# State scan of an RWKV layer: the outer products and the read-out products move from GpSimd to VectorE

**Trace summary.** One profiled execution on the slowest core, in us unless ns is written; L12 is line 12 of the kernel. 1 busy time (PEld: TensorE's weight loads), 2 busy tenths in 40 slices (PEclk: granted clock), 3 DMA queues, 4 the chain that ended last, 5 costly groups with the idle time before them and its releaser, 6 DMA issues. The chain is left out here.

```text
span 6090.6 us, 63799 instructions
## 1 busy us (share of the span) xinstructions
PE 3566.7 (59%) x20010; PEld 2310.4 (38%) x20012; DVE 3148.8 (52%) x10041; ACT 1166.3 (19%) x3167; POOL 595.7 (10%) x372
## 2 busy tenths in 40 slices
PE   3640110110113884996778868356799495768997
PEld 1220000000001454885477835134445262444665
DVE  1219999999995472113255648655300103744452
ACT  1100000000001350221200028422111010322441
POOL 0001211211210002002042200000000202000000
PEclk7875555555556796998866669567698696889998
DMA  1020101101100003443000000000000232000000
GB/s 59 32 77 17 33 17 33 33 18 32 33 18 20 11 2 155 172 177 117 0 7 7 0 12 3 17 6 5 2 35 0 80 109 44 2 13 1 1 1 29
DMA packets 233710, 217.78 MB, mean 36 GB/s; under 512 B 179144, under 2 KB 213530, under 8 KB 228955
## 3 DMA queue, kind: packets, MB, share of 16 engines
q1 hardware_dynamic: 219226, 114.86, 6.8%
q0 software_dynamic: 14208, 99.63, 4.6%
HBM read 171.45 MB, written 42.99 MB: 35 GB/s over the span
## 5 line engine op out<-in xcount | busy, mean ns | idle before, releaser
L3499 PE MATMUL psum<-L0s_read,L0s_pick 128*32 128x512 f32 x256 | 148.1, 744 | 1337.0 <-POOL L0s_read L3477 1337.0
L3499 PEld LDWEIGHTS psum<-L0s_read,L0s_pick 128*32 128x32 f32 x256 | 32.5, 133 | 1452.5 <-issue 1452.5
L3531 DVE TENSOR_TENSOR L0s_t<-L0s_hist,L0s_jin 128x64 f32<-128x64 f32 x1024 | 314.3, 307 | 90.1 <-POOL L0s_add L3468 27.5
L3532 DVE TENSOR_TENSOR L0s_t<-L0s_hist,L0s_jin 128x64 f32<-128x64 f32 x1024 | 318.0, 311 | 0.0
L3511 ACT ACTIVATE L0s_out<-psum 32x512 f32<-32x512 f32 x32 | 18.8, 586 | 1507.7 <-PE psum L3499 1507.7
L2609 PE MATMUL psum<-L0f_xc,L0f_w 128*128 128x256 f32 x1344 | 300.6, 382 | 8.7 <-DMA L0f_w<-in_L_ffn_experts,L0f_experts 8.7
L3538 DVE TENSOR_TENSOR L0s_t<-L0s_jin,L0s_ts 128x64 f32<-128x64 f32 x1024 | 293.8, 287 | 0.0
L3540 DVE TENSOR_TENSOR L0s_hist<-L0s_t 128x64 f32<-128x64 f32 x1024 | 256.9, 251 | 35.2
L3536 DVE TENSOR_TENSOR L0s_t<-L0s_t,L0s_add 128x64 f32<-128x64 f32 x1024 | 274.4, 268 | 0.0
L2609 PEld LDWEIGHTS psum<-L0f_xc,L0f_w 128*128 128x128 f32 x1344 | 255.4, 192 | 43.3 <-issue 9.0
L2651 DVE TENSOR_TENSOR L0f_inner_h<-psum,L0f_gated 128x256 f32<-128x256 f32 x168 | 71.3, 424 | 365.9 <-ACT L0f_gated L2629 365.8
(11 more groups left out here) (813 smaller groups left out, 7697.5 us busy)
## 6 DMA issues: line engine op xcount, KB each, us to landing
L2f_w<-in_L_ffn_eW POOLq DMA_DIRECT2D x16, 1024.0 KB, 8.6
L0s_jin<-L0a_rows_decay SPq DMA_DIRECT2D x64, 128.0 KB, 2.9
L0s_jin<-L0a_rows_akn SPq DMA_DIRECT2D x64, 128.0 KB, 3.2
L0s_jin<-L0a_rows_kn SPq DMA_DIRECT2D x64, 128.0 KB, 3.4
L0s_jin<-L0a_rows_v SPq DMA_DIRECT2D x64, 128.0 KB, 3.3
L0f_slot_rows<-L0f_slots_zero SPq DMA_DIRECT2D x6, 1024.0 KB, 8.7
L0f_x<-L0f_slot_rows SPq DMA_DIRECT2D x24, 256.0 KB, 9.4
L0f_out_rows<-L0f_y SPq DMA_DIRECT2D x24, 256.0 KB, 9.6
```

The lines of the kernel that those rows point to most:

```text
L3499: mm = pe.matmul(k.ps[half][:BH, :], pick[:], read[:, ts(half, HALF), c, :], start=c == 0, stop=c == KD - 1)
L3531: dve.tensor_tensor(t_a[:], prev, row(1), ALU.mult).then_inc(step, 1)
L3532: dve.tensor_tensor(t_b[:], prev, row(0), ALU.mult).then_inc(step, 1)
```

**Starting point.**

| | us |
|---|---|
| median of 3 runs | 6098.27 |
| lowest and highest | 6091.33, 6100.05 |
| the profiled execution, its own time | 6092.37 |
| its span in the profile | 6090.6 |

**Computes.**

```python
def step(wkv, x):                      # wkv: [b, h, j, k], j and k of 16
    d, a, knt, rk, vt, rt = x
    tmp = jnp.einsum('bhj,bhjk->bhk', a * knt, wkv)
    wkv = d[..., None] * wkv - knt[..., None] * tmp[:, :, None, :] + vt[..., None] * rk[:, :, None, :]
    return (wkv, jnp.einsum('bhij,bhj->bhi', wkv, rt))
wkv0 = jnp.zeros((B, H, N, N), queries.dtype)
_, out_t = jax.lax.scan(step, wkv0, xs)          # 1024 steps
```

**Change tried.** VectorE makes both kinds of products itself: the four `add` instructions of a chunk just before its 64 steps, the four `read` instructions just after them. GpSimd has no work left in the scan. ScalarE now waits for the stores of all earlier chunks, not of all but the last, before it writes `out`. The shapes and access patterns of the products are as they were.

```diff
--- before.py
+++ after.py
@@ -3455,38 +3455,6 @@
                     store(NSC // 2 - 1, u)
                 stored.wait(sp, 16 * NSC)
 
-            @block.gpsimd
-            def _(pool):
-                add_ready.start(pool)
-                read_ready.start(pool)
-
-                def make_add(i, u):
-                    n = i * 2 + u
-                    landed[u].wait(pool, (i + 1) * 16 * LOADS)
-                    hist_ready.wait(pool, n - 1)
-                    for c in range(KD):
-                        a = pool.tensor_tensor(add[:, u, :, c, :], jin[:, u, 3].rearrange("p j t -> p t j"),
-                                               kin[:, u, 0, c, :].unsqueeze(2).broadcast_to([P, SC, D]), ALU.mult)
-                    a.then_inc(add_ready.sem, 1)
-
-                def make_read(i, u):
-                    n = i * 2 + u
-                    hist_ready.wait(pool, n + 1)
-                    sum_ready.wait(pool, n * NH)
-                    for c in range(KD):
-                        a = pool.tensor_tensor(read[:, :, c, :], hist[:, u, :, c, :], kin[:, u, 1, c, :].unsqueeze(2).broadcast_to([P, SC, D]), ALU.mult)
-                    a.then_inc(read_ready.sem, 1)
-
-                make_add(0, 0)
-                with pool.Fori(0, NSC // 2 - 1) as i:
-                    make_add(i, 1)
-                    make_read(i, 0)
-                    make_add(i + 1, 0)
-                    make_read(i, 1)
-                make_add(NSC // 2 - 1, 1)
-                make_read(NSC // 2 - 1, 0)
-                make_read(NSC // 2 - 1, 1)
-
             @block.tensor
             def _(pe):
                 sum_ready.start(pe)
@@ -3505,14 +3473,28 @@
                 with act.Fori(0, NSC // 2) as i:
                     for u in range(2):
                         n = i * 2 + u
-                        stored.wait(act, (n - 1) * 16)
+                        stored.wait(act, n * 16)
                         for half in range(NH):
                             sum_ready.wait(act, n * NH + half + 1)
                             act.activation(out[:, u, :, ts(half, HALF)], k.ps[half][:BH, :].rearrange("s (t j) -> s j t", j=D), ACT.Copy).then_inc(out_ready.sem, 1)
 
             @block.vector
             def _(dve):
-                hist_ready.start(dve)
+                for x in (hist_ready, add_ready, read_ready):
+                    x.start(dve)
+
+                def make_add(u):
+                    for c in range(KD):
+                        a = dve.tensor_tensor(add[:, u, :, c, :], jin[:, u, 3].rearrange("p j t -> p t j"),
+                                              kin[:, u, 0, c, :].unsqueeze(2).broadcast_to([P, SC, D]), ALU.mult)
+                    a.then_inc(add_ready.sem, 1)
+
+                def make_read(n, u):
+                    hist_ready.wait(dve, n + 1)
+                    sum_ready.wait(dve, n * NH)
+                    for c in range(KD):
+                        a = dve.tensor_tensor(read[:, :, c, :], hist[:, u, :, c, :], kin[:, u, 1, c, :].unsqueeze(2).broadcast_to([P, SC, D]), ALU.mult)
+                    a.then_inc(read_ready.sem, 1)
                 dve.memset(state0, 0.0).then_inc(step, 1)
                 dve.wait_ge(step, 1)
                 with dve.Fori(0, NSC // 2) as i:
@@ -3520,8 +3502,8 @@
                         n = i * 2 + u
                         dve.sem_clear(step)
                         landed[u].wait(dve, (i + 1) * 16 * LOADS)
+                        make_add(u)
                         add_ready.wait(dve, n + 1)
-                        read_ready.wait(dve, n - 1)
                         done = 0
                         for t in range(SC):
                             prev = hist[:, u, t - 1] if t else hist[:, 1 - u, SC - 1]
@@ -3542,6 +3524,7 @@
                             done += 6
                         dve.wait_ge(step, done)
                         dve.sem_inc(hist_ready.sem, 1)
+                        make_read(n, u)
 
 
 def rwkv(k):
```

**Effect.** The edit saved 1.1% of the run time.

| | before | after |
|---|---|---|
| median of 4 runs, us | 6096.91 | 6030.26 |
| lowest and highest, us | 6091.33, 6100.05 | 6023.79, 6035.49 |
| ratio after/before, 95% interval | | 0.9891 [0.9874, 0.9908] |
| span of the profiled execution, us | 6090.6 | 6033.6 |

A forecast was written before the change was run, and what follows sets the result against it. VectorE's serial chain of 64 steps per chunk was taken to set the stage's time. Saving 229 us, adding 201 us and regaining some 8 us by back-to-back issue gave about 35 us less: 6063 us, between 6015 and 6092.

The forecast's parts named there:

- the main cause: VectorE's scan steps: instructions started beside a GpSimd product lose some 13.5 us per chunk, about 211 us, which the change removes.
- What was put on VectorE in exchange: VectorE's chain per chunk: four read and four add products, 4.8 and 7.3 us; with waits 12.6 us, 201 us in all.
- back-to-back issue: VectorE's added products: issuing them back to back should give some 8 us back.
- 6.4 us of waits: VectorE's chain: waits that come with the added products, estimated at 0.4 us per chunk.
- the 6025 us: Added products on VectorE: if the stride costs nothing, a chunk pays 10 us and the time is near 6025 us.
- The step that failed: Between chunks of the scan: gaps of about 1.9 us per chunk, 28 us in all, not counted among the savings.
- The ends: Scan's ends: the change removes GpSimd's 9.9 us ahead of the first step and 7.7 us behind the last.
- loads, sums and stores would stay hidden: Beside the scan: loads, sums and stores still have most of a chunk to hide in.

**Why the prediction was right on the cause and low on the gain.**

The forecast was 6063 us, 35 us less; measured were 6030.26 us, 66.6 us less. The direction and the main cause held. One term was mis-sized.

**The main cause.** In the kernel before, a GpSimd product and a VectorE instruction with two SBUF operands did not run side by side. VectorE's 64-element instructions beside a product took 1.8 to 2.5 us instead of 0.25, those with one operand 0.20 us as ever. This blocking is the main cause of the gain, and the change took it away: the busy time of the six step groups fell from 1673.8 to 1461.4 us, by 212.4 us. The forecast had 211. That it was GpSimd's being busy and not the waits on it is shown by a run of the changed kernel in which GpSimd made 120 idle products on tiles of its own, for which nothing waited: 195 us more. The Trainium skill, page "SBUF — State Buffer", section "🔬 SBUF: two separate sides", says that VectorE and GpSimd share a pair of ports under an exclusive lock, held for the whole instruction, and that a VectorE operation with two SBUF inputs needs it where GpSimd reads SBUF. The trace agrees: 1.99 us beside a product of 1.92 us, 0.20 us for the reduction.

**What was put on VectorE in exchange.** The forecast priced an add product at 1.84 us, after a reduction elsewhere in the kernel that also walks its operand with a large stride, and a read product at 1.21 us, and took some 8 us off for back-to-back issue: 187 us of products and, apart from them, 6.4 us of waits. Measured were 7.3 us for four add products and 4.63 for four read products, 16 x 11.93 = 191 us, with 8 us saved by back-to-back issue. The step was right, and 4 us low: the two kinds of product differ in the operand from `jin` or `hist`, and the stride of `jin` costs (1891 - 1218) / 1024 = 0.66 ns per element on VectorE too. The measured time lies near the 6025 us that the forecast had given for a stride that costs nothing, but not for that reason. The Trainium skill, page "SBUF — State Buffer", section "Door 1: The DMA port swizzle", has SBUF in lines of 16 bytes, with a penalty for each access that goes to a new one. Here `jin` goes 256 bytes from element to element and `hist` four within runs of 16, and the durations are on its side; that line length was not varied.

**The step that failed.** The forecast counted 28 us of gaps between the chunks, 1.9 per chunk, gave no cause for them, and left them in the sum as if they would stay. 24 of them went. Before, VectorE stood still for 3.6 us at each of the seven loop ends, which the profile put down to a load of `v` that had long landed. It was the jump back. VectorE's last step was done and nothing was queued, and no load was moving. In the changed kernel four read products of 4.63 us are queued when the jump comes, and cover it. Turning the loop of the changed kernel so that the jump came ahead of the read products, with the same instructions in the same order and no work on GpSimd, brought six gaps of 3.2 us back and cost 17.7 us. Moving only the read products to VectorE took the gaps away with GpSimd still at work (6062.4 us), moving only the add products, which stand behind the jump, did not (seven gaps, 23.0 us, 6064.1 us). The Trainium skill, page "Runtime: NRT & Kernel Launch", section "🔬 Instruction fetch mechanics", says that a taken branch to code outside the sequencer's small window has to wait for that code to be fetched. The traces agree in what they show, 3.2 to 3.6 us at each jump over a body of two chunks. That a shorter body would jump faster was not tried.

The gap would not have been worth as much by itself. In the kernel before GpSimd's read products ran through it, and a period with a jump took only 0.16 us longer than one without (90.76 against 90.60 us). It became worth its length only once VectorE had those products to itself: then six bare jumps cost 17.7 us, and seven covered ones nothing that shows.

**The ends.** GpSimd's 9.8 us ahead of the first step became 7.25 us, and the 7.6 us behind the last became 4.63, as forecast. That loads, sums and stores would stay hidden held too: VectorE waited for none of them after the first rows.

**The sum.** Saved 212.4 + 9.8 + 7.6 + 28.0 us, added 191 us of products and 4.1 us of small waits: 62.7 us. The scan became 63.9 us shorter in the profiles (1452.4 to 1388.5 us). The forecast, at some 35 us, left out the 28.0 us of idle time between chunks. Its other misses nearly cancel: products 4 us too cheap, waits 2.3 us too long, and a loss beside GpSimd 1.4 us too small.

**What stays open.** Behind the scan the profiled execution after is 6.7 us longer than the one before (4204.8 against 4198.1 us), in stages that the change doesn't touch. It is the size of the spread between runs of one kernel (9 to 12 us), and was not looked into.

**Half changes.** Moving only the add products was worth 28 us, moving only the read products 30 us, and the whole change 62 to 67 us, by which runs of the kernel before it is compared with. With a spread of some 10 us between runs of one kernel, it is not shown whether the halves add up. They are different sums: the add products alone move the collision to VectorE's long products and keep the gaps, the read products alone lose the gaps and keep the collision with the steps.

**What to carry to other kernels.**

Do not count work that is given to GpSimd beside a chain of small two-operand VectorE instructions as hidden: here 17.5 us of it per chunk cost the chain 13 to 14 us, while VectorE could do the same work in 11.9 us. Compare the two prices before splitting; the sign here was a maximum of 2.5 us at a median of 0.26 in a line's durations. At the end of a loop of an engine that sets the pace, keep long instructions queued over the jump: here 4.63 us of them covered one that showed as 3.2 to 3.6 us where it was bare. And before a gap is priced, look at what runs in it.

**What the runs showed of the hardware.**

- The turn-taking works both ways. GpSimd's read products took 1.92 us beside the small step instructions of the kernel before, and 3.45 us in the median beside VectorE's add products, which take 1.89 us alone (only the add products moved to VectorE).
- A GpSimd product of 1024 elements took 2.48 us with a strided operand and 1.92 us without; VectorE's took 1.89 and 1.22 us.
- The profile names a releaser for an idle time that ends with no wait behind it. The gap at the jump was put down to a load in two kernels (the one before, and the one with only the add products moved) and to "issue" in a third (the loop turned).
